# Edge weights kept by edge block and finished head by head, with nine gathers issued in the front

### What does this kernel compute?

```python
h = (x @ W.T).reshape(n, h_, d_)
...
e = jax.nn.leaky_relu(e_src + e_dst, NEG_SLOPE)
e = e * (1.0 + et_emb[edge_type])
e = e * edge_weight[:, None]
e_max = jnp.zeros((n, h_), x.dtype).at[dst].max(e)
e = jnp.exp(e - e_max[dst])
e_sum = jnp.zeros((n, h_), x.dtype).at[dst].add(e)
alpha = e / (e_sum[dst] + 1e-10)
msg = h_src * alpha[:, :, None]
out = jnp.zeros((n, h_, d_), x.dtype).at[dst].add(msg).reshape(n, h_ * d_)
```

### What does the change do?

The weights stay in edge blocks (315 blocks of 128 edges, 105 rows times three, 8 heads each), so the products with the selection matrices become three plain transposes a head. A unit's weights are now found by the place of its first block, a register on VectorE. SLOT holds that place times 16 plus the node slot; ScalarE takes the slot by a division's rest, in both edge passes. The computation of the places adds a product and a reduction over 89 x 10 elements on VectorE, ahead of the look-ups. The two predicated copies and the subtraction run head by head, and each head signals TensorE. Three row products are issued between the heads. GpSimd issues the first nine gathers at the end of the front, into a region of RES; the ring has 10 slots.

```diff
+def places_of(nc, SLOT, u, engine):
+    return nc.values_load_multi_w_load_instructions(SLOT[0:1, u:min(u + 8, UNITS)], engines=[engine], min_val=0, max_val=16 * NBL + NW - 1, ...)[1]
+def slot_of(nc, place):
+    return nc.s_assert_within(place % 16, 0, NW - 1, ...)
...
# front, GpSimd
+            pool.wait_ge(idx_sb, 1)
+            pool.wait_ge(h_dr, 16 * NT)
+            for s in range(PREFILL):
+                pool.indirect_dma_start(m.G0[:, s, :], None, m.h_rows,
+                                        bass.IndirectOffsetOnAxis(ap=IDX0[:, s:s + 1], axis=0)).then_inc(m.g_ld[s], 16)
# front, VectorE: places of the units
+            dve.scalar_tensor_tensor(PK, SL[:, 2, :], 16.0, m.iota_f[:, 0:NW], ALU.mult, ALU.add)
+            dve.drain()
+            dve.tensor_copy(NE[:, 0:1], PK[:, 0:1])
+            dve.tensor_tensor(NE[:, 1:NW], PK[:, 1:NW], PK[:, 0:NW - 1], ALU.subtract)
...
+            dve.tensor_tensor(UB, UGE, NE.unsqueeze(1).to_broadcast((P, UNITS + 1, NW)), ALU.mult)
...
-            dve.tensor_scalar(SLOT, KU[:, 0:UNITS], -1.0, None, ALU.add)
+            dve.tensor_reduce(UP, UB, AX.X, ALU.add)
...
+            dve.scalar_tensor_tensor(UP, iota_u, 16.0, UP, ALU.mult, ALU.add)
+            dve.drain()
+            dve.tensor_scalar(SLOT[:, 0:UNITS + 1], UP, 16.0 * NBL + NW - 1, None, ALU.min)
# front, VectorE: end
-            dve.copy_predicated(BW[R, :, :], over(first), g_first[R, :].unsqueeze(2).to_broadcast((RL, H, CL)))
-            dve.drain()
-            dve.copy_predicated(BW[R, :, :], over(last), g_last[R, :].unsqueeze(2).to_broadcast((RL, H, CL)))
-            dve.drain()
-            dve.tensor_tensor(flat(SE), flat(SE), flat(BW), ALU.subtract)
-            dve.drain().then_inc(diff, 1)
+            for h in range(H):
+                dve.copy_predicated(BW[R, h, :], first.bitcast(U32)[R, :], g_first[R, h:h + 1].to_broadcast((RL, CL)))
+                dve.drain()
+                dve.copy_predicated(BW[R, h, :], last.bitcast(U32)[R, :], g_last[R, h:h + 1].to_broadcast((RL, CL)))
+                dve.drain()
+                dve.tensor_tensor(SE[R, h, :], SE[R, h, :], BW[R, h, :], ALU.subtract).then_inc(diff, 1)
# front, ScalarE: end
             for h in range(H):
                 act.wait_ge(w_ps, h + 1)
-                act.activation(m.WTS[:, :, h], PS[h][:, 0:NS], ACT.Exp)
+                act.activation(WTS[:, :, h, :], PS[h % 6][:, 0:3 * P].rearrange("p (k e) -> p k e", k=3)[:, :, R], ACT.Exp)
+                act.drain().then_inc(w_sb, 1)
# front, TensorE: end
-            row_product(6)
-            row_product(7)
             pe.wait_ge(lv_ready, 1)
             ... (four small transposes)
-            row_product(8)
+            row_product(6)
             pe.wait_ge(lv_done, 1)
             ... (two small transposes)
-            row_product(9)
-            pe.wait_ge(diff, 1)
             pe.wait_ge(idx_sb, 3)
             for h in range(H):
-                if h == 6:
-                    pe.wait_ge(h_sb, NT)
+                if h < NT - 7:
+                    row_product(7 + h)
+                pe.wait_ge(diff, h + 1)
+                if h >= 6:
+                    pe.wait_ge(w_sb, h - 5)
                 for k in range(3):
-                    ins = pe.matmul(PS[h][:, 0:NS], SE[R, h, k * P:(k + 1) * P], SEL[R, k, :], start=(k == 0), stop=(k == 2))
+                    ins = pe.transpose(PS[h % 6][:, k * P:k * P + RL], SE[R, h, k * P:(k + 1) * P], m.ident[R, R])
                 ins.then_inc(w_ps, 1)
# edge pass of the attention
-SLOTS = 11
+SLOTS = 10
...
-            for s in range(NS):
+            for s in range(PREFILL, NS):
...
                 if s % UNIT == 0:
-                    dve.tensor_copy(EXPS[:, s // UNIT % 2, :, :], m.WTS[:, s:s + UNIT, :])
+                    u = s // UNIT
+                    if u % 8 == 0:
+                        places[:] = places_of(nc, SLOT, u, mybir.EngineType.DVE)
+                    dve.tensor_copy(EXPS[:, u % 2, :, :], m.WTS[:, bass.ds(places[u % 8] // 16 * H, UNIT * H)].rearrange("p (j h) -> p j h", j=UNIT))
...
-                    act.copy(m.ACC.rearrange("p a d -> p (a d)")[:, bass.ds(slots[u % 8] * AW, AW)].rearrange("p (b x) -> p b x", b=2), SUMS)
+                    act.copy(m.ACC.rearrange("p a d -> p (a d)")[:, bass.ds(slot_of(nc, places[u % 8]) * AW, AW)].rearrange("p (b x) -> p b x", b=2), SUMS)
```

More of the change, by code:

```diff
@@ L66 @@
 ARENA = 26 * 1024 + 640
-PERS = 3 * NS + 2 * UNITS + NW * (NW + 2)
+PERS = 3 * NS + 2 * UNITS + 2 + NW * (NW + 2)
 PERS_AT = ARENA - PERS
 AW = H * (HD + 1)
+PREFILL = 9
 INVALID = 5000.0
@@ L120, in build @@
         m.XSTU = sb("XSTU", [P, 3 * GT * D])
-        m.WTS = m.XSTU[:, 0:NS * H].rearrange("p (s h) -> p s h", h=H)
+        m.WTS = m.XSTU[:, 0:(NBL + UNIT) * H]
+        m.G0 = m.RES.rearrange("p a d -> p (a d)")[:, 0:PREFILL * AW].rearrange("p (r x) -> p r x", r=PREFILL)
         m.ident = sb("ident", [P, P])
@@ L192, in persistent @@
     KEEP = take(UNITS)
-    SLOT = take(UNITS).bitcast(I32)
+    SLOT = take(UNITS + 2).bitcast(I32)
     NODE = take(NW).bitcast(I32)
@@ L197, in persistent @@
     return IDX0, IDX1, DSTS, KEEP, SLOT, NODE, SHIFT, MK
+def places_of(nc, SLOT, u, engine):
+    return nc.values_load_multi_w_load_instructions(SLOT[0:1, u:min(u + 8, UNITS)], engines=[engine], min_val=0, max_val=16 * NBL + NW - 1,
+                                                    skip_runtime_bounds_check_because="computed from the counts and clamped to this range")[1]
+def slot_of(nc, place):
+    return nc.s_assert_within(place % 16, 0, NW - 1, skip_runtime_bounds_check_because="the slot of one of the NW node tiles")
 def load_inputs(nc, m):
@@ L485, in edge_weights @@
     NE, UN, KEY, RK = (spare(NW) for _ in range(4))
+    PK, UB = spare(NW), spare((UNITS + 1) * NW).rearrange("p (u k) -> p u k", k=NW)
     LT, LTN = (spare(NW * NW).rearrange("p (a b) -> p a b", a=NW) for _ in range(2))
@@ L493, in edge_weights @@
     UGE = spare((UNITS + 1) * NW).rearrange("p (u k) -> p u k", k=NW)
-    KU = spare(UNITS + 1)
+    KU, UP = spare(UNITS + 1), spare(UNITS + 1)
     iota_u, row3 = tiny(UNITS + 1), tiny(3)
@@ L510, in edge_weights @@
     sc_ps, sc_read = (sem("s4_" + n) for n in ("sc_ps", "sc_read"))
-    lv_ready, lv_done, small_ps, diff, w_ps, h_ps, h_sb, h_dr = (sem("s4_" + n) for n in (
-        "lv_ready", "lv_done", "small_ps", "diff", "w_ps", "h_ps", "h_sb", "h_dr"))
+    lv_ready, lv_done, small_ps, diff, w_ps, w_sb, h_ps, h_sb, h_dr = (sem("s4_" + n) for n in (
+        "lv_ready", "lv_done", "small_ps", "diff", "w_ps", "w_sb", "h_ps", "h_sb", "h_dr"))
     LOOKS = 4
@@ L559, in _ @@
             pool.memset(STG, 1.0)
+            pool.memset(m.XSTU[:, NBL * H:(NBL + UNIT) * H], 0.0)
             pool.memset(m.deg[:, :], 0.0)
@@ L862, in _ @@
                 row(i)
+            WTS = m.WTS[:, 0:NBL * H].rearrange("p (r k h) -> p k h r", k=3, h=H)
             for h in range(H):
                 act.wait_ge(w_ps, h + 1)
-                act.activation(m.WTS[:, :, h], PS[h][:, 0:NS], ACT.Exp)
+                act.activation(WTS[:, :, h, :], PS[h % 6][:, 0:3 * P].rearrange("p (k e) -> p k e", k=3)[:, :, R], ACT.Exp)
+                act.drain().then_inc(w_sb, 1)
             act.drain()
@@ L1066, in first_layer @@
     WR = [None, take(KD * D).rearrange("p (k n) -> p k n", k=KD)]
-    G = take(SLOTS * AW).rearrange("p (r x) -> p r x", r=SLOTS)
+    XR = take(KD * TOK).rearrange("p (k n) -> p k n", k=KD)
+    STG = take(4 * D).rearrange("p (r d) -> p r d", r=4)
+    RB = take(NREL * D).rearrange("p (r d) -> p r d", r=NREL)
+    conf_t = take(TOK)[0:NEXP, :]
+    G = [m.G0[:, r, :] for r in range(PREFILL)] + [take(AW) for r in range(PREFILL, SLOTS)]
     small = carver_of(take(420))
@@ L1082, in first_layer @@
     placed, part, moved = once(NS), once(NS), once(NW)
[L1083 to L1086, removed]
     take = carver_of(m.ROWS[:, len(ROW_NAMES) // 2:, :].rearrange("p a d -> p (a d)"))
@@ L1090, in first_layer @@
     B2 = take(D)[0:NEXP, :]
-    take = carver_of(m.XSTU[:, NS * H:])
-    conf_t = take(TOK)[0:NEXP, :]
     OWN = PS[7]
@@ L1168, in _ @@
             done = 0
-            for s in range(NS):
+            for s in range(PREFILL, NS):
                 if s >= SLOTS:
                     pool.wait_ge(step_done, s - SLOTS + 1)
-                pool.indirect_dma_start(G[:, s % SLOTS, :], None, m.h_rows,
+                pool.indirect_dma_start(G[s % SLOTS], None, m.h_rows,
                                         bass.IndirectOffsetOnAxis(ap=IDX0[:, s:s + 1], axis=0)).then_inc(m.g_ld[s % SLOTS], 16)
@@ L1189, in message @@
                 dve.wait_ge(m.g_ld[s % SLOTS], 16 * (s // SLOTS + 1))
-                g = G[:, s % SLOTS, :].rearrange("p (h d) -> p h d", h=H)
+                g = G[s % SLOTS].rearrange("p (h d) -> p h d", h=H)
                 dve.tensor_tensor(g, g, EXPS[:, s // UNIT % 2, s % UNIT, :].unsqueeze(2).to_broadcast((P, H, HD + 1)), ALU.mult).then_inc(msg_ready, 1)
```

(15 more changed lines are left out.)

### Where does the old version spend its time?

One profiled execution on the slowest core, in us unless ns is written; L12 is line 12 of the kernel. 1 busy time (PEld: TensorE's weight loads), 2 busy tenths in 40 slices (PEclk: granted clock), 3 DMA queues, 4 the chain that ended last, 5 costly groups with the idle time before them and its releaser, 6 DMA issues. The chain is left out here.

```text
span 1842.4 us, 17977 instructions
## 1 busy us (share of the span) xinstructions
PE 1537.5 (83%) x5732; PEld 937.3 (51%) x5732; DVE 979.0 (53%) x2314; ACT 355.9 (19%) x626; POOL 799.5 (43%) x866
## 2 busy tenths in 40 slices
PE   3479676699999999999999676979789699798685
PEld 2466355487776677676655332435245254253241
DVE  5689487876985886686562313442432423423321
ACT  2301122122222122122110001112132121221201
POOL 3410176675563455355100007646564564655300
PEclk9599899899999999999989888999999899999885
DMA  6161199575465556557322239736464463555400
GB/s 205 28 199 64 59 344 306 143 203 148 124 183 161 162 165 196 174 172 184 100 71 85 66 110 357 255 112 199 119 183 140 137 173 103 168 146 138 83 12 11
DMA packets 107026, 275.83 MB, mean 150 GB/s; under 512 B 23407, under 2 KB 29612, under 8 KB 106709
## 3 DMA queue, kind: packets, MB, share of 16 engines
q0 software_dynamic: 60576, 194.55, 37.0%
q1 hardware_dynamic: 42559, 75.25, 12.3%
q10 hardware_dynamic: 3806, 5.01, 0.9%
HBM read 252.33 MB, written 22.41 MB: 149 GB/s over the span
## 5 line engine op out<-in xcount | busy, mean ns | idle before, releaser
L1172 POOL DMA_INDIRECT arena<-h_rows,arena x352 | 344.2, 978 | 264.5 <-POOLq L517 120.6
L1654 POOL DMA_INDIRECT arena<-rel_rows,arena x352 | 345.4, 981 | 202.5 <-issue 78.0
L1873 PE MATMUL PSA<-arena,ROWS 128*128 128x512 f32 x704 | 346.1, 634 | 98.0 <-ACTq L1825 37.7
L1409 PE MATMUL PSA<-arena,ROWS 128*128 128x260 f32 x1408 | 344.9, 400 | 63.4 <-DVE arena L1191 39.6
L1409 PEld LDWEIGHTS PSA<-arena,ROWS 128*128 128x128 f32 x1408 | 275.1, 199 | 131.5 <-issue 52.5
L1873 PEld LDWEIGHTS PSA<-arena,ROWS 128*128 128x128 f32 x704 | 136.5, 201 | 288.6 <-issue 205.3
L1670 DVE TENSOR_SCALAR ROWS<-PSA,arena 128x128 f32<-128x128 f32 x352 | 116.5, 349 | 262.6 <-PE PSA L1873 259.5
L1191 DVE TENSOR_TENSOR arena<-arena,PSA 128x520 f32<-128x520 f32 x352 | 241.2, 685 | 14.9 <-DMA arena<-h_rows,arena 14.8
L1008 POOL TENSOR_TENSOR sd<-mv,eps 128x2 f32<-128x2 f32 x45 | 8.8, 195 | 344.5 <-DVEq L1002 344.4
L1420 PE MATMUL PSA<-X,arena 128*128 128x256 f32 x640 | 147.3, 384 | 0.0
L1430 PE MATMUL PSA<-arena 128*128 128x512 f32 x320 | 144.0, 593 | 3.2 <-DVEq L1286 3.2
(11 more groups left out here) (351 smaller groups left out, 1520.8 us busy)
## 6 DMA issues: line engine op xcount, KB each, us to landing
ROWS<-in_L_gnn_rel_W SPq DMA_DIRECT2D x10, 1024.0 KB, 7.7
arena<-in_L_gnn_rel_W SPq DMA_DIRECT2D x10, 1024.0 KB, 7.7
rel_rows<-RES SPq DMA_DIRECT2D x40, 250.0 KB
arena<-qt SPq DMA_DIRECT2D x16, 585.0 KB
arena<-h_rows,arena POOLq DMA_INDIRECT x352, 3.9
arena<-rel_rows,arena POOLq DMA_INDIRECT x352, 3.8
arena<-in_L_ffn_W SPq DMA_DIRECT2D x16, 256.0 KB, 4.7
arena<-in_L_ffn_W SPq DMA_DIRECT2D x8, 512.0 KB, 9.1
```

The lines of the kernel that those rows point to most:

```text
L1172: pool.indirect_dma_start(G[:, s % SLOTS, :], None, m.h_rows, bass.IndirectOffsetOnAxis(ap=IDX0[:, s:s + 1], axis=0)).then_inc(m.g_ld[s % ...
L1409: ins = pe.matmul(PS[q][:, 0:AW // 2], OH[:, s % UNIT, :], G[:, s % SLOTS, q * (AW // 2):(q + 1) * (AW // 2)], start=False, stop=False, sk ...
L1654: pool.indirect_dma_start(G[:, s % SLOTS2, :], None, m.rel_rows, bass.IndirectOffsetOnAxis(ap=IDX1[:, s:s + 1], axis=0)).then_inc(m.g_ld[s ...
L1873: pe.matmul(SUM[:, :], OH[:, s % UNIT, :], G[:, r, :], start=False, stop=False, skip_group_check=True).then_inc(step_done, 1)
```

### How long did it take before?

| | before |
|---|---|
| median of 3 runs | 1844.4 us (1840.51 to 1846.71) |
| profiled execution, own time | 1844.21 us |
| its span in the trace | 1842.4 us |
| granted TensorE clock, mean | 0.922 |
| TensorE products busy | 1537.5 us (83%) |
| VectorE busy | 979.0 us (53%) |
| GpSimd busy | 799.5 us (43%) |
| store of a tile of h rows, issue to landing | 2.0 us |
| stretch 94 to 205 us: TensorE, VectorE busy | 89.10, 93.88 us of 111 |
| stretch 205 to 223 us: TensorE, VectorE, DMA | 16.55, 0.19 us of 18, DMA share 0.00 |
| stretch 223 to 238.2 us: TensorE, VectorE, DMA | 6.49, 10.60 us of 15.2, DMA share 0.90 |

### Faster or slower?

Change in run time: +0.36%.

The changed kernel took 1850.59 us (median of 17 runs, 1842.40 to 1858.71) beside 1843.63 us of before (17 runs, 1839.28 to 1848.27): a ratio of 1.0036, 95% interval 1.0021 to 1.0051. It is 0.36% slower, where 6 us less had been forecast. The profiled execution took 1846.08 us with a span of 1844.3 us and a mean granted clock of 0.917.

What follows compares the result with a forecast made beforehand. TensorE was taken to bound the kernel as a whole, but not where the change acts. Front 4 us plus first unit 3 us less register work 1 us gave 6 us less: 1838 us, range 1830 to 1846.

Steps and rivals of the forecast that it cites:

- Register work: Edge passes: register loads on VectorE and the division by 16 ahead of ScalarE's copy cost perhaps 1 us together.
- Gathers in the front: End of the front: nine gathers wait for h's last row, take 11.3 us at 1.26 us each, end about 215.5.
- 4 us there: End of the front: it ends near 218.5, after gathers and the added scan, 4 us earlier than before.
- a first unit with its rows landed: Start of the next block: with nine rows landed, VectorE's 0.9 us a message sets the pace; about 3 us go.
- the arithmetic on the places: Front, VectorE's chain ahead of the look-ups: the added scan over units, a product, a reduction and small ones, adds some 2.9 us.
- The blends head by head: Front, VectorE: blends go head by head, about 1.6 us a head, and begin some 5 us earlier.
- about 209: Front: the chain of blends and each head's transposes would end near 209 instead of 222, no longer the last.
- Three transposes: Front, TensorE: each head's three products become three transposes, estimated at 1.1 us instead of 2.1.
- the loop of products, copy and scaling: Next block, after the first units: this loop sets the pace, 1.4 us of waiting a unit, 18 times; lead buys no more.
- The strongest way to no gain: Both edge passes: register work lengthens the unit's loop by 0.2 us, some 45 units, 9 us, giving 1847 us.

### Why was the prediction wrong?

It forecast 6 us less, 1838 us; the kernel took 1850.59 us, 7 us more.

**The main cause.** The change added two words to an arena that is cut from the end of a buffer, so that the array of unit places began 8 bytes lower. The lines that did it are not among those of the diff shown ahead:

```diff
-PERS = 3 * NS + 2 * UNITS + NW * (NW + 2)
+PERS = 3 * NS + 2 * UNITS + 2 + NW * (NW + 2)
...
-    SLOT = take(UNITS).bitcast(I32)
+    SLOT = take(UNITS + 2).bitcast(I32)
```

From there a load of eight registers takes 1.85 us on VectorE and 1.76 us on ScalarE, instead of 0.6 and 0.55. VectorE makes eleven of them in the first edge pass, in the middle of its work, and TensorE waits. With the arena 64 bytes larger instead of 8, and nothing else altered, the changed kernel took 1841.51 us beside 1846.01 of before, a ratio of 0.9975 (0.9961 to 0.9988) instead of 1.0036 (1.0021 to 1.0051): 0.6 points, some 11 us. That is 4.5 us less than before, not far from the 6 forecast. The changed kernel run a second time stood at 1.0018 (0.9989 to 1.0046); by that the shift cost 0.4 points, some 8 us. Taking the loads out of VectorE altogether gave 0.9976, no better than loads of 0.6 us, though ScalarE's loads stayed slow in that kernel.

**Register work of "perhaps 1 us together": this is the step that failed.** The forecast put the register loads on VectorE and the division ahead of ScalarE's copy at that sum without a row for a load; ScalarE's loads stood in the trace of before, at 0.55 us. Against the kernel without loads on VectorE, which took 1839.31 us beside 1844.76 of the changed kernel, the loads of 1.85 us cost 5.5 us in the medians, and 8 us by the end of the first edge pass in the traces. Most of that comes in steps, at the first unit, at unit 16 and at unit 40, where VectorE had no lead. At unit 40 it was more than the load itself: TensorE waited 2.69 us and its next 16 products took 5.43 us at a mean granted clock of 0.69 over that stretch, part of it at the lower of the two levels; with the short loads, behind a wait of 1.44 us, they took 3.75 us at full clock. The Trainium skill ("DMA: Bandwidth & Descriptors", section "Latency and other measured facts") gives about 600 ns as the floor of a `tensor_load`. VectorE's loads agree with the array at its old offset or 64 bytes below it (594 to 598 ns, minimum to median); ScalarE's were a little under that floor (543 to 549 ns), and with the array 8 bytes lower both took three times as long.

**Gathers in the front: priced as a wait that ends last, not as a loss.** The forecast saw that the nine gathers would end the front, and still counted 4 us there and 3 us for a first unit with its rows landed. The front gave 3 us, and that it came so near is luck. The forecast had the gathers done at 215.5, as they were, and then added 2.9 us for the arithmetic on the places, which did not come on top; and it had nothing for GpSimd's leaving, which took 4.2 us after the end of its last gather instruction, so that the next block began at 220.0. Without them it began at 210.8. The first unit then took 16.7 us from the start of the block, and 16.8 us with the rows landed: the 3 us did not come, because VectorE's clearing of buffers and its load covered the time in which the gathers land. Without VectorE's loads the rows in place were worth 2 us (13.7 us instead of 15.7). With the gathers issued in the next block, and the slow loads still there, the kernel took 1836.15 us beside 1842.77 of before (0.9967) and 1844.76 of the changed kernel run beside it. So the early gathers are a second cost of the same size, 9 us of the front. Against the forecast they weigh less, since it had most of that time in its sum. The two costs do not add up in full: with both taken out the kernel took 1833.53 us beside 1842.33 (0.9952).

**Right.** The blends head by head began 4.3 us earlier (forecast: some 5), the transposes ended at 205.9 and ScalarE's exponentials at 210.0 (forecast: about 209). Three transposes took 0.4 to 0.8 us, less than the 1.1 estimated. The added arithmetic on the places took 2.8 us ahead of the look-ups (forecast: 2.9), though the front's end was not the later for it. After the first unit the loop of products, copy and scaling set the pace, with 1.4 us a unit.

**The strongest way to no gain** was named as register work that lengthens the loop of products, copy and scaling by 0.2 us a unit in both edge passes. Its time, 1847 us, came nearer than the forecast, but by luck: ScalarE's register arithmetic ahead of the copy went from 46 to 79 ns, 0.03 us a unit, and the cost came in VectorE's loads instead.

**Open.** The changed kernel's times are spread wider (1836.81 to 1858.71 over both sets of runs) than those of before, and its two ratios, 1.0036 and 1.0018, differ; with 64 bytes the runs lie between 1837.06 and 1846.56. One thing that differs from trace to trace is the pace behind a wait of 2 to 3.3 us of TensorE: the next 16 products take 5.1 us or more at some of them and 3.75 us at others. Whether that makes the spread was not shown. Nor do the traces show all of the difference in the medians: at the end of the first edge pass the changed kernel stood some 3 us behind before in both traces, and their spans were 1844.3 and 1840.2 us beside 1842.4. Why the loads cost 0.2 points in the kernel before and 0.4 to 0.6 in the changed one is not settled either, nor where in the address the limit lies: two offsets 8 bytes apart were tried, and one 64 bytes from the first. As the eleven loads start 32 bytes apart and all of them were short at one offset and slow (1842 ns at the least) at the other, it is not one load in two that is slow.

### What carries over to other kernels?

When a change resizes an arena that other arrays are cut from, compare the durations of instructions that it did not touch: here ScalarE's register loads went from 0.55 to 1.76 us in both edge passes, which the page does not count as busy time. A load of registers on an engine that feeds TensorE is a wait in its stream, to be priced from a row and placed where that engine has a lead. Work moved ahead of a barrier pays only if it ends before what else holds the barrier; ask when the barrier would fall without it.

### What did the runs show of the hardware?

- A load of eight registers from the on-chip buffer took 594 to 598 ns (VectorE) and 543 to 547 ns (ScalarE), minimum to median, with the array at one offset, and 1842 to 1854 and 1748 to 1758 ns 8 bytes lower; 64 bytes lower it was short again. The Trainium skill ("SBUF — State Buffer", section "Operand start alignment") asks for a start at a multiple of the element's size, 4 bytes here, and says of this that it is about legality, not speed. All three offsets keep to it, and the loads show a difference in speed.
- With gathers under way GpSimd left the front later than its last instruction ended: its last gather instruction ended at 215.5, the rows of that gather had landed at 218.3, its drain ended at 219.7 and the next block began at 220.0. With no gathers in the front the next block began at 210.8, 0.3 us after ScalarE, the last engine there, was done. Whether the drain waits for the landing is not shown.
- Behind a wait of TensorE of 2 to 3.3 us the next 16 products could come fast or slow, and the wait alone did not decide it: they took 5.43 us after 2.04 us in the kernel before and after 2.69 us in the changed one, but 3.75 us after 2.77 us later in the same trace of the changed kernel, and after 3.17 us with the arena 64 bytes larger. After waits of 1.44 and 1.82 us they took 3.75 us.
